# Moving the side work of two attentions to other places among the eight pairs of heads

**Profiler page.** How to read it: one execution, slowest core, us unless ns; L and a number is a source line. 1 busy time by engine, 2 the same in 40 slices (tenths; PEclk the granted TensorE clock), 3 DMA queues, 4 the chain that set the end, 5 groups by cost and what they waited for, 6 DMA issues and landing times. The chain is left out here.

```text
span 2020.5 us, 37363 instructions
## 1 busy us (share of the span) xinstructions
PE 1693.5 (84%) x13074; PEld 1085.7 (54%) x13103; DVE 1461.6 (72%) x4098; ACT 947.0 (47%) x3204; POOL 362.8 (18%) x301
## 2 busy tenths in 40 slices
PE   6998899979998888695665988997888998966995
PEld 2333466636663444363333655664666666655884
DVE  5888799779977997445895787786576677731776
ACT  3553366436643553122774565663555555612230
POOL 0553056305530554000000000000000000002111
PEclk8999999999998999755786899987899999967998
DMA  5343133213321221201920000000011111004330
GB/s 218 102 126 106 45 99 108 68 55 97 108 66 35 54 64 33 73 3 51 222 88 0 1 1 1 1 1 1 21 42 64 42 42 43 1 10 138 102 115 9
DMA packets 79370, 124.28 MB, mean 62 GB/s; under 512 B 17806, under 2 KB 49935, under 8 KB 75600
## 3 DMA queue, kind: packets, MB, share of 16 engines
q1 hardware_dynamic: 77360, 117.68, 20.1%
q0 software_dynamic: 1824, 4.21, 0.6%
HBM read 89.31 MB, written 31.24 MB: 60 GB/s over the span
## 5 line engine op out<-in xcount | busy, mean ns | idle before, releaser
L1792 POOL TENSOR_TENSOR scan_out<-scan_out,bc 128x512 f32<-128x512 f32 x256 | 324.8, 1269 | 467.8 <-DVE gs L1263 368.3
L1308 DVE TENSOR_TENSOR_SCAN scan_out<-gbank,dbx 128x512 f32<-128x512 f32 x256 | 313.2, 1223 | 18.6 <-ACT dbx L767 1.3
L1930 PE MATMUL ybank<-scan_out,ident 128*128 128x512 f32 x512 | 293.3, 655 | 32.1 <-POOL scan_out L1792 31.6
L1891 PE MATMUL cbank<-gs,a_part 128*128 128x8 f16 x5120 | 173.1, 167 | 24.4 <-DVE gs L1295 22.2
L1267 DVE TENSOR_TENSOR dbx<-um,bc 128x504 f32<-128x504 f32 x256 | 171.1, 668 | 11.4 <-ACT dbx L767 11.3
L763 ACT ACTIVATE gbank<-ee,a_coef 128x504 f32<-128x504 f32 x256 | 173.5, 678 | 8.2 <-DVE scan_out L1308 2.4
L1811 POOL DMA_INDIRECT xs_dram<-x_row,pos_u x16 | 15.7, 979 | 864.5 <-DVEq L1729 859.9
L1891 PEld LDWEIGHTS cbank<-gs,a_part 128*128 128x128 bf16 x5120 | 151.6, 98 | 31.6 <-DVE gs L1295 23.0
L797 ACT ACTIVATE s_cur<-cbank 128x16 f32<-128x16 f32 x256 | 47.1, 184 | 231.1 <-PE cbank L1891 231.1
L1930 PEld LDWEIGHTS ybank<-scan_out,ident 128*128 128x128 f32 x512 | 78.5, 192 | 113.8 <-POOL scan_out L1792 99.3
L1884 PEld LDWEIGHTS cbank<-pparts,identb 128*128 128x128 bf16 x768 | 53.2, 103 | 145.9 <-ACT v_stage L781 76.8
(11 more groups left out here) (288 smaller groups left out, 3468.8 us busy)
## 6 DMA issues: line engine op xcount, KB each, us to landing
bc<-bcd SPq DMA_DIRECT2D x64, 512.0 KB, 5.0
w<-in_w SPq DMA_DIRECT2D x11, 1024.0 KB, 5.0
xs_dram<-no_row SPq DMA_DIRECT2D x1, 8995.0 KB, 58.8
kT_dram<-x_row SPq DMA_DIRECT2D x32, 256.0 KB, 5.4
v_dram<-v_stage SPq DMA_DIRECT2D x32, 256.0 KB, 4.8
x_kT<-kT_dram SPq DMA_DIRECT2D x8, 1024.0 KB, 4.9
x_v<-v_dram SPq DMA_DIRECT2D x8, 1024.0 KB, 4.9
v_ctx<-in_ctxT SPq DMA_DIRECT2D x32, 128.0 KB, 4.9
```

The source lines that it names most:

```text
L1308: dve.tensor_tensor_scan(hh[:, u % 2].rearrange("p b t -> p (b t)"), gbank[u % 2][:, :], dbx[:, u % 2].rearrange("p b t -> p (b t)"), 0.0, ...
L1792: pool.tensor_tensor(hc[:, u % 2, :], hh[:, u % 2].rearrange("p b t -> p (b t)"), bc[:, u // 4, 1, :], ALU.mult).then_inc(hc_ready, 1)
L1891: ins = pe.matmul(cbank[u % 2][:, m * B:(m + 1) * B], a_parts[a][:, k, m * P:(m + 1) * P], gs2[:, g, k * B:(k + 1) * B], start=False, stop ...
L1930: pe.matmul(ybank[u % 4][:, :], ident[:, :], hc[:, u % 2, :], start=False, stop=True, skip_group_check=True).then_inc(hc_used, 1)
```

**Old kernel.**

| what | value |
|---|---|
| time, median of 3 runs | 2023.75 us (2021.84 to 2024.46) |
| the profiled execution's own time | 2022.32 us |
| its span in the profile | 2020.5 us |
| TensorE busy | 1693.5 us (84%) |
| VectorE busy | 1461.6 us (72%) |
| ScalarE busy | 947.0 us (47%) |
| first to last scores of self-attention | 1098.0 to 1387.9 us |
| first to last scores of cross-attention | 1424.1 to 1763.9 us |

**Reference program.**

```python
def _L1_attn_ref(x, ln_g, ln_b, w_qkv, b_qkv, w_ent, b_ent, w_out, b_out):
    ...
    xn = (x - mu) / jnp.sqrt(var + 1e-06) * ln_g + ln_b
    qkv = xn @ w_qkv.T + b_qkv                       # 16 heads of 16
    ...
    scores = jnp.where(causal[None, None], scores, -jnp.inf)
    probs = jax.nn.softmax(scores / TEMP, axis=-1)
    gate = jnp.clip(jax.nn.sigmoid(xn @ w_ent.T + b_ent), 0.1, 2.0)[:, None, None, :, 0]
    out = jnp.einsum('bhqk,bhkd->bhqd', probs * gate, v)
    ...
    return (out @ w_out.T + b_out) * 0.1

def _L1_xattn_ref(x, context, ln_gamma, ln_beta, w_q, w_kv, w_out, b_out, gate):
    xn = _layernorm(x, ln_gamma, ln_beta)
    q = (xn @ w_q).reshape(B, SQ, NUM_HEADS, DIM_HEAD)   # 16 heads of 64
    k, v = jnp.split(context @ w_kv, 2, axis=-1)
    ...
    attn = jax.nn.softmax(jnp.einsum('bqhd,bkhd->bhqk', q * SCALE, k), axis=-1)
    out = jnp.einsum('bhqk,bkhd->bqhd', attn, v).reshape(B, SQ, INNER)
    return (out @ w_out + b_out) * jnp.tanh(gate[0])
    ...
x = _layernorm(x + _L1_attn_ref(x, ...))
x = _layernorm(x + _L1_xattn_ref(x, ctx_1024, ...))
```

**Change tried.** Slots only are moved, and the output product of cross-attention is issued as two halves (rows 0 to 127, then rows 128 to 255) in two slots. The instructions of the attentions stay the same in number and shape.

Self-attention, TensorE: the output product from late 1 to mid 1, the queries from late 2 to mid 3, the keys from mid 3 to late 3, the gate from late 3 to late 4. ScalarE reads the turned rows at late 2 (was mid 2), the queries at late 3 (was early 3), the keys at mid 4 (was mid 3), the gate at mid 5 (was early 4), and masks the keys at late 4 to 7 (was 3 to 6). VectorE keeps its places.

Cross-attention, TensorE: the output product's halves at mid 1 and mid 2 (was whole at late 1), the turned rows at mid 3 (was mid 2), the queries 0 to 3 at mid 4, 5, 6 and 7 (were late 3, mid 4, 5 and 6). ScalarE reads all of them at "late" of the same pair. VectorE: the bias at late 2 (was late 1), the residual sum at late 3 (was late 2), the end of the norm at late 5 (was late 4).

```diff
         plan_a = Plan(b_full, b_free, plan_f.end, staged(
...
-            attention_uses({2: [("xt", 1, 7)], 3: [("k", 1, 7)], 5: [("v", 1, 6)]},
-                           {1: [("out", -1, 7)], 2: [("q", 1, 7)], 3: [("ge", 1, 7)]}, ((0, 0, 6), (4, 1, 7))),
+            attention_uses({1: [("out", -1, 7)], 2: [("xt", 1, 7)], 3: [("q", 1, 7)], 5: [("v", 1, 6)]},
+                           {3: [("k", 1, 7)], 4: [("ge", 1, 7)]}, ((0, 0, 6), (4, 1, 7))),
...
-        X_MID = {2: "xt", 4: ("q", 1), 5: ("q", 2), 6: ("q", 3)}
-        X_LATE = {3: ("q", 0)}
+        X_MID = {3: "xt", 4: ("q", 0), 5: ("q", 1), 6: ("q", 2), 7: ("q", 3)}
...
# ScalarE, self-attention
-                        if (when, p) == ("mid", 2):
+                        if (when, p) == ("late", 2):
                             normalised(nxt, "xt", "ln_g", "ln_b", a_xnT)
-                        if (when, p) == ("early", 3):
+                        if (when, p) == ("late", 3):
                             a_queries(nxt)
-                        if (when, p) == ("mid", 3):
+                        if (when, p) == ("mid", 4):
                             a_keys(nxt)
-                        if (when, p) == ("early", 4):
+                        if (when, p) == ("mid", 5):
                             a_gate(nxt)
-                        if when == "late" and 3 <= p < 7:
-                            a_masked(nxt, p - 3)
+                        if when == "late" and 4 <= p < 8:
+                            a_masked(nxt, p - 4)
# ScalarE, cross-attention
-                    if (when, p) == ("late", 3) and not first:
+                    if (when, p) == ("late", 4) and not first:
                         inverse_root("x1", prev)
...
+                    if when == "late" and p in X_MID and not last:
...
# VectorE, cross-attention
-                        if (when, p) == ("late", 1):
+                        if (when, p) == ("late", 2):
                             att_bias(prev, "b_out2")
-                        if (when, p) == ("late", 2):
+                        if (when, p) == ("late", 3):
                             att_sum(prev, "x1", tg[:, :])
-                        if (when, p) == ("late", 4):
+                        if (when, p) == ("late", 5):
                             norm_end("x1", prev, both(prev), halves(resb))
# TensorE, self-attention
-                    key = {("mid", 2): "xt", ("late", 2): "q", ("mid", 3): "k", ("late", 3): "ge", ("mid", 5): "v"}.get((when, p))
+                    key = {("mid", 2): "xt", ("mid", 3): "q", ("late", 3): "k", ("late", 4): "ge", ("mid", 5): "v"}.get((when, p))
...
-                    if (when, p) == ("late", 1) and not first:
+                    if (when, p) == ("mid", 1) and not first:
                         a_out(b.near(-1))
# TensorE, cross-attention
-            def x_out(b):
-                pl.wait_freed(pe, ("o", NP // 2 - 1), b)
-                pl.wait_free(pe, "out", b)
-                for h in range(2):
-                    ins = product(banks[7][:, h * D:(h + 1) * D], [(w["oT"][:, p, h * P:(h + 1) * P], w_o2[:, p, :]) for p in range(NP)])
-                pl.fills(ins, "out")
+            def x_out(b, h):
+                if h == 0:
+                    pl.wait_freed(pe, ("o", NP // 2 - 1), b)
+                    pl.wait_free(pe, "out", b)
+                ins = product(banks[7][:, h * D:(h + 1) * D], [(w["oT"][:, p, h * P:(h + 1) * P], w_o2[:, p, :]) for p in range(NP)])
+                if h:
+                    pl.fills(ins, "out")
...
-                    key = {"mid": X_MID, "late": X_LATE}[when].get(p)
-                    if key and not last:
-                        x_project(b.near(1), key)
-                    if (when, p) == ("late", 1) and not first:
-                        x_out(b.near(-1))
+                    if when == "mid" and p in X_MID and not last:
+                        x_project(b.near(1), X_MID[p])
+                    if when == "mid" and p in (1, 2) and not first:
+                        x_out(b.near(-1), p - 1)
```

More of the change, by code:

```diff
@@ L517, in build_program @@
             [("xt", 0, 7), ("q", 0, 7), ("k", 0, 7), ("ge", 0, 7), ("v", 0, 6)] + first_scores,
-            attention_uses({2: [("xt", 1, 7)], 3: [("k", 1, 7)], 5: [("v", 1, 6)]},
-                           {1: [("out", -1, 7)], 2: [("q", 1, 7)], 3: [("ge", 1, 7)]}, ((0, 0, 6), (4, 1, 7))),
+            attention_uses({1: [("out", -1, 7)], 2: [("xt", 1, 7)], 3: [("q", 1, 7)], 5: [("v", 1, 6)]},
+                           {3: [("k", 1, 7)], 4: [("ge", 1, 7)]}, ((0, 0, 6), (4, 1, 7))),
             [("out", B - 1, 7)]))
-        X_MID = {2: "xt", 4: ("q", 1), 5: ("q", 2), 6: ("q", 3)}
-        X_LATE = {3: ("q", 0)}
+        X_MID = {3: "xt", 4: ("q", 0), 5: ("q", 1), 6: ("q", 2), 7: ("q", 3)}
         plan_x = Plan(b_full, b_free, plan_a.end, staged(
             [(key, 0, 7) for key in ["xt"] + [("q", m) for m in range(4)]] + first_scores,
-            attention_uses({p: [(key, 1, 7)] for p, key in X_MID.items()},
-                           {**{p: [(key, 1, 7)] for p, key in X_LATE.items()}, 1: [("out", -1, 7)]},
+            attention_uses({**{p: [(key, 1, 7)] for p, key in X_MID.items()}, 1: [("out", -1, 7)]}, {},
                            [(2 * g, g, 6) for g in range(NP // 2)]),
@@ L1078, in beside @@
                         x_sums(b, p // 2 - 1)
-                    if (when, p) == ("late", 3) and not first:
+                    if (when, p) == ("late", 4) and not first:
                         inverse_root("x1", prev)
-                    key = {"mid": X_MID, "late": X_LATE}.get(when, {}).get(p)
-                    if key and not last:
-                        if key == "xt":
+                    if when == "late" and p in X_MID and not last:
+                        if X_MID[p] == "xt":
                             normalised(nxt, "xt", "gam", "bet", x_xnT)
-                        elif key[0] == "q":
-                            x_queries(nxt, key[1])
+                        else:
+                            x_queries(nxt, X_MID[p][1])
                 attention(b, last, beside)
@@ L2270, in _ @@
             weighted_values(b7, NP - 1)
-            x_out(b7)
+            for h in range(2):
+                x_out(b7, h)
             pe.wait_ge(in_b3, 16 * 2)
```

**Estimate beforehand.** TensorE was taken to set the pace in cross-attention (busy 274.86 of 305 us). Gains of 17 us there and 4 us in self-attention make 21 us, less 4 us for the clock, giving 2007 us, range 1997 to 2021.

**Effect.** The edit saved 1.6% of the run time.

The changed kernel took 1993.12 us (median of 4 runs, 1979.11 to 1998.57) against 2023.08 us before (2021.84 to 2024.46): a ratio of 0.9839, with a 95% interval of 0.9805 to 0.9874. It is faster by some 30 us, and its runs are spread over 19 us where those of before lie within 3 us. The profiled execution is the slowest of the four: 1998.57 us, span 1996.8 us, mean granted clock 0.891; the others had 0.892, 0.892 and 0.903.

A forecast was written before the change was run, and what follows sets the result against it.

The forecast's parts named there:

- In cross-attention the waits of pairs 1 to 3 go, 1.4 us a batch is left: Cross-attention, TensorE before its transposes: products moved into mid cut waits from 4.4 to 1.4 us a batch.
- That is 2.8 us a batch over six full batches, 17 us: Cross-attention: waits falling from 4.4 to 1.4 us, with 0.2 for the split, save 2.8 us a batch, 17 us.
- 0.2 us a batch for making the output product in two halves: Cross-attention, TensorE: splitting the output product was expected to cost 0.2 us a batch.
- Self-attention brings 4 us: Self-attention: output product in mid 1 covers a 1.23 us wait; net some 0.6 us a batch, 4 us in all.
- The new wait for the keys: Self-attention, late 3: keys right behind queries in bank 7, which ScalarE reads only after its copy; about 0.5 us.
- the 0.95 us of pair 0 stay: Self-attention, pair 0: the wait of 0.95 us was expected to remain.
- 4 us off for the clock, as denser work may lower it in cross-attention: Cross-attention: denser work may bring the 0.84 clock of self-attention's busiest stretches; 4 us taken off the 21 us gain.
- The strongest way to the other side: Denser cross-attention granted 0.90, not 0.99: TensorE's 274.86 us become 302, kernel ends about 2030 us; slower given 0.13.

**Why the prediction was wrong.**

The forecast was 2007 us (1997 to 2021), faster; the kernel took 1993.12 us, so the direction held and the size did not: 17 us of gain were forecast and 30 came.

The main cause of the gain: in cross-attention TensorE set the pace and stood idle 4.4 us a batch before its transposes, waiting for weights that VectorE normalised late because parts of a layer norm and the residual sum came first. The change put half an output product of TensorE, which doesn't need those weights, before the transposes of pairs 1 and 2, and moved the residual sum from pair 3 to pair 4, where a query product covers it. The waits fell to 1.36 us a batch and the batch from 44.8 us to between 41.4 and 41.6 us. With cross-attention changed alone the kernel took 2001.1 us against 2024.03, so this is 23 of the 30 us. The rest came from self-attention and varies from run to run: against those 2001.1 us, seven of ten runs of the changed kernel took 1993.1 to 1999.0 us, 2 to 8 us less, and three took 1979.1 to 1984.9 us, 16 to 22 us less.

Point by point:

- *In cross-attention the waits of pairs 1 to 3 go, 1.4 us a batch is left.* Right: 1.36 us was left. It was expected in pairs 0, 3 and 4 (0.86, 0.3, 0.2) and stands in pair 0 (0.70), pair 4 (0.21) and before the second query product (0.45).
- *That is 2.8 us a batch over six full batches, 17 us.* Mis-sized, and this is a step that failed: it brought 22.9 us. The forecast had taken off 0.2 us a batch for making the output product in two halves; the halves take 3.56 us each, the whole took 7.1, and with the product whole in the first place the kernel took 2000.13 us, the same. Measured are 3.2 to 3.4 us a batch, 22 to 24 us over seven intervals instead of six, and 24.7 us between the first and last scores. One batch of the kernel before was longer by 1.6 us (46.43 us where the others took 44.79), as the lower clock fell into it behind the wait of 1.97 us; this too is gone.
- *Self-attention brings 4 us.* The second term that failed. With self-attention changed alone, four of ten runs took 2020.70 to 2023.18 us at a mean clock of 0.89, about 2 us below the kernel before, and six took 2006.75 to 2009.58 us at 0.90, about 16 us below. The wait of pair 1 did go (1.23 us), and so did 0.20 us in pair 2, which the forecast did not count. The new wait for the keys, put at 0.5 us, was 0.2 us: the product behind the weighted values starts 0.97 us after them, where elsewhere it is 0.77. The forecast also said that the 0.95 us of pair 0 stay. In the profiled execution they are gone, but only because TensorE comes to pair 0 at the lower clock. What it had wrong is the clock, which turned this gain into nothing in some executions: the stage took 289.7 us as before (289.9), with 11.4 us less of waits and a mean clock of 0.85 in place of 0.90.
- *4 us off for the clock, as denser work may lower it in cross-attention.* The step that was wrong in its mechanism. Cross-attention became denser (96% busy instead of 90%) and its clock rose from 0.99 to 1.00. The forecast had taken stretches of 37.55 us busy in 40 at a clock of 0.84 as dense work that lowers the clock; they hold no more products than a stretch of 35.23 us busy at 0.96, so the busy time came of the clock. In self-attention the clock did fall with the change, but dense work is not enough for it: with VectorE's work on the values left out, which takes away the wait of 2.25 us before the transposes of pair 7, TensorE was busier than ever (38.9 of 40 us) at a clock of 1.00, and the stage took 252.1 us. The strongest way to the other side, 0.90 in a denser cross-attention, stood on the same mechanism and did not come.

The trace agrees with what the Trainium skill's page "TensorE: Matmul & The Clock Gate" says under "What's actually happening", that the throttled state is the default and activity releases it: the two busiest stretches here, cross-attention at 96% and self-attention with 38.9 of 40 us, had 1.00. Under "HAM oscillation — how this bites in real kernels" the same page of the Trainium skill describes a kernel in which each turn of a loop has a wait for a DMA of some 3 to 5 us that brings the clock down, so that the price is paid every turn. The traces here show the same once a batch in self-attention, but with a shorter wait: 2.25 us, for VectorE, and pairs without a product in mid around it.

What stays open: no execution of the lower level was profiled, so where its 14 us lie is inferred from the mean clock alone. That clock is a weak guide: three of 16 runs of the kernel before read 0.890 to 0.891, where the others read 0.895 to 0.897, and took no longer (2022.37 to 2025.24 us). The kernel before had the same wait before pair 7's transposes, yet its clock fell behind that wait in three of seven batches (for 3, 14 and 10 us), and in the other four only behind the wait of pair 1, for 3 us; the changed kernel's fell behind pair 7 in all seven, for 7 to 14 us in six of them. Why the new order makes these stretches longer was not tested. Cross-attention showed the same: with only its output product moved, so that the wait of 1.33 us is covered and that of 1.97 us stays, the clock fell behind the 1.97 us in all of the first six batches, where before it did in one of them, and 6.4 us were gained where 8 to 10 were expected.

**What to carry to other kernels.**

Where one engine sets the pace and waits now and then for a helper, look at what the helper does just before, and put work that needs nothing from it into that very gap, or move the helper's side work to where such work already stands; the order costs nothing. The gain is about the wait times the number of turns, if no wait is left for the clock to fall behind: here covering one of two waits brought less than its length, and taking both away brought all of it. Cutting the filler in two brought nothing here, where the second gap was only 0.24 us. Count a wait of TensorE twice: once for itself and once for what may run at half clock behind it. When a stretch looks busy, read its clock before calling it dense, and when the time has two levels, compare all runs and not one profile before crediting a change.

**What the runs showed of the hardware.**

A wait of 2.25 us once in a batch of about 37 us, between pairs with no product in mid, was followed by 7 to 14 us at 1.2 GHz in six of seven batches; with it gone and a wait of 0.94 us in pair 0 left, the clock read 0.99 from 1124 to 1350 us. A wait of 1.97 us once in a batch of 44 to 45 us was followed by the lower clock in one of six batches when a wait of 1.33 us stood 16 us ahead of it, and in six of six when that one was covered. With self-attention changed alone the same program took either of two levels, 14 us apart, from run to run (clock 0.890 and 0.900), while the kernel before stayed within 4.5 us in 16 runs. The Trainium skill's page "TensorE: Matmul & The Clock Gate" says, under "What's actually happening", that how much runs at the low clock differs from run to run with the phase of the monitor; that this is what chooses the level here was not shown by any run.
